# The order of the first group's start in an attention kernel: maxima, turned tile and weight rounding

**Profile.** The page is one execution under the profiler, slowest core; times in us unless marked ns, Lnnn a source line. Parts: engine busy times, 40 slices in busy tenths (PEclk is TensorE's granted clock), DMA queues, the critical chain, the costliest instruction groups (busy, mean ns, idle before and its releaser), DMA issues.

```text
span 335.1 us, 7118 instructions; the slowest of 8 cores (331.5 to 335.1 us)
## 1 busy us (share of the span) xinstructions
PE 324.1 (97%) x2262; PEld 267.7 (80%) x2265; DVE 244.4 (73%) x770; ACT 220.4 (66%) x570; POOL 193.8 (58%) x186
## 2 busy tenths in 40 slices
PE   7999999999999999999999999999999999999993
PEld 2768697897896987987978776888998777759992
DVE  2789888898888888888988538554276877545974
ACT  3468998978879779788789714744336888603320
POOL 0636078369779678788654721187757984302331
PEclk9999999999999999999999999988889999999987
DMA  7379321302211112012012114004352221000000
GB/s 191 106 208 312 112 68 33 115 5 80 65 35 34 33 35 68 1 35 65 6 33 65 35 33 157 1 2 126 101 168 63 65 72 55 4 0 2 2 0 31
DMA packets 11188, 21.98 MB, mean 66 GB/s; under 512 B 4112, under 2 KB 4752, under 8 KB 10768
## 3 DMA queue, kind: packets, MB, share of 16 engines
q1 hardware_dynamic: 11152, 21.53, 21.8%
HBM read 21.00 MB, written 0.52 MB: 64 GB/s over the span
## 4 chain that ended last, share of the span: by engine, by line
PE 84%; DVE 5%; issue 3%; ACT 2%; POOL 2%; DMA 2%; POOLq 0%; DVEq 0%; SPq 0%; ACTq 0%
PE bank L460 11%; PE bank L427 11%; PE bank L382 9%; PE bank L443 9%; PE bank L1206 6%; PE bank L469 5%; PE bank L1789 5%; PE bank L1230 4%; PE bank L1469 4%; PE bank L1482 3%; PE bank L408 3%; PE bank L136 2%; PE bank L1116 2%; PE bank L1504 2%; DMA a_o_t<-in_x_cols 2%
## 5 line engine op out<-in xcount | busy, mean ns | idle before, releaser
L629 ACT ACTIVATE a_probs<-bank,a_nmax 128x256 f32<-128x256 f32 (+3 forms) x128 | 67.0, 530 | 13.9 <-DVE a_nmax L763 12.8
L763 DVE CUSTOM_DVE_ANT_0 bank<-bank,mask_rows 128x256 f32<-128x256 f32 (+3 forms) x128 | 60.7, 506 | 5.4 <-PE bank L427 5.0
L427 PE MATMUL bank<-a_k_t,a_q_t 128*128 128x256 f32 (+2 forms) x256 | 60.5, 345 | 0.7 <-ACT a_probs L629 0.7
L930 POOL TENSOR_TENSOR a_qk<-a_q_cos,a_q_sin 128x320 f32<-128x320 f32 (+2 forms) x36 | 28.7, 797 | 43.1 <-DVE a_q_sin L738 43.1
L443 PE MATMUL bank<-ident,a_probs 128*128 128x128 f32 x320 | 47.2, 274 | 0.4 <-ACT a_probs L629 0.3
L443 PEld LDWEIGHTS bank<-ident,a_probs 128*128 128x128 f32 x320 | 37.5, 140 | 5.4 <-ACT a_probs L629 2.1
L637 ACT COPY a_probs_t<-bank 128x512 f32<-128x512 f32 x64 | 36.8, 589 | 7.2 <-PE bank L443 6.6
L427 PEld LDWEIGHTS bank<-a_k_t,a_q_t 128*128 128x128 f32 x256 | 38.3, 189 | 3.7 <-issue 3.0
L382 PE MATMUL bank<-a_w_qkv,x_t 128*128 128x384 f32 x192 | 39.3, 342 | 1.0 <-ACT x_t L667 1.0
L460 PE MATMUL bank<-a_probs_t,a_v 128*64 128x512 f32 (+3 forms) x256 | 38.0, 439 | 0.0
L382 PEld LDWEIGHTS bank<-a_w_qkv,x_t 128*128 128x128 f32 x192 | 32.5, 188 | 2.3 <-issue 1.5
(11 more groups left out here) (180 smaller groups left out, 697.6 us busy)
## 6 DMA issues: line engine op xcount, KB each, us to landing
a_spread<-a_by_row SPq DMA_DIRECT2D x32, 128.0 KB, 2.9
a_w_raw<-in_w_qkv SPq DMA_DIRECT2D x8, 384.0 KB, 3.9
w_raw<-in_w_experts SPq DMA_DIRECT2D x5, 512.0 KB, 3.5
a_ug_raw<-in_w_ug SPq DMA_DIRECT2D x8, 256.0 KB, 4.1
a_w_out<-in_w_o SPq DMA_DIRECT2D x1, 2048.0 KB, 13.5
raw_room<-in_w_experts SPq DMA_DIRECT2D x4, 512.0 KB, 4.2
down<-in_w_dp SPq DMA_DIRECT2D x1, 1024.0 KB, 6.7
raw_room<-in_w_qk SPq DMA_DIRECT2D x1, 1024.0 KB, 5.1
```

The lines of the kernel that those rows point to most:

```text
L427: mm = pe.matmul(s_bank[c][:, col:col + wide], q_t[:, h, t * P:(t + 1) * P], k_t[m][:, 0:wide], start=(m == 0 and (t, col) == tiles[0]), s ...
L629: e = act.activation(probs[:, h % 2, PROB_AT[t]:PROB_AT[t] + w], s_bank[c][:, col:col + w], ACT.Exp, bias=nmax[:, h % 2, t:t + 1], scale=- ...
L763: m = dve.tensor_tensor_reduce(at, at, mask_rows[:, T - (t + 1) * P:], -1.0, -MASKED, ALU.add, ALU.min, nmax[:, h % 2, t:t + 1])
L930: return pool.tensor_tensor(qk[:, t, lo:hi, :].rearrange("p h d -> p (h d)"), q_cos[:, ring, at], q_sin[:, ring, at], ALU.add)
```

**Old kernel.**

| what | value |
|---|---|
| median of 3 runs | 334.52 us (334.21 to 334.7) |
| the profiled execution's own time | 336.91 us |
| span of its slowest core (core 4) | 335.1 us |
| PE busy | 324.1 us, 97% |
| DVE busy | 244.4 us, 73% |
| ACT busy | 220.4 us, 66% |
| POOL busy | 193.8 us, 58% |
| chain that ended last, shares | PE 84%, DVE 5%, issue 3%, ACT 2%, POOL 2%, DMA 2% |
| copy of a turned tile on ScalarE (L637) | 589 ns mean |

**Computes.**

```python
q = (x @ Wq).reshape(B, T, HQ, DH).transpose(0, 2, 1, 3)
kv = (x @ Wkv).reshape(B, T, 2, HK, DH)
...
q = q * cos + _rotate_half(q) * sin
k = k * cos + _rotate_half(k) * sin
scores = jnp.einsum('bhqd,bhkd->bhqk', q, k) * scale
scores = jnp.where(causal, -jnp.inf, scores)
attn = jax.nn.softmax(scores.astype(jnp.float32), axis=-1).astype(x.dtype)
out = jnp.einsum('bhqk,bhkd->bhqd', attn, v)
...
x = _layernorm(x + _L0_attn_ref(x, L0_attn_Wq, L0_attn_Wkv, L0_attn_Wo), axis=-1)
```

**Patch.** On VectorE, the maxima of the first head's third chunk come ahead of the subtraction for the second head's queries and of the last late rotation. On ScalarE, the first turned tile of the first group is copied ahead of the rounding of the late heads, and the rounding of the third group's weights moves behind the copy of the first head's second turned tile. On GpSimd, the rest of those weights is taken after the next group's four additions.

```diff
@@ scalar @@
                     if i:
                         round_ug(i - 1)
                         round_wo(i - 1)
-                    else:
-                        round_qk(0, 2)
-                        round_weights(2)
                     if i:
                         take_pv(i - 1, 1)
                     take_turned(i, 0, 0)
+                    if i == 0:
+                        round_qk(0, 2)
                     exp(i, 1, 2)
...
                     exp(i, 1, 0)
                     take_turned(i, 0, 1)
+                    if i == 0:
+                        round_weights(2)
                     exp(i, 2, 2)
@@ vector @@
                 maxima(0, 0, 2)
-                rest_q(0, 1)
                 maxima(0, 0, 0)
-                take_late(3)
                 for i in range(G0):
                     maxima(i, 0, 1)
+                    if i == 0:
+                        rest_q(0, 1)
+                        take_late(3)
@@ gpsimd @@
                 for i in range(G0):
-                    if i == 0:
-                        rest_weights(2)
-                    else:
+                    if i:
                         normalise(i - 1, 0)
                     if i < LAST:
                         add_rotated(i + 1, 0)
...
                     if i < LAST:
                         for t in range(2, TT):
                             add_rotated(i + 1, t)
+                    if i == 0:
+                        rest_weights(2)
```

**Forecast.** At 18 to 34 us the chain of waits runs over ScalarE, TensorE and VectorE in turn, with little slack; afterwards TensorE leads to the end. 334.5 + 0.9 = 335.4 us, range 334.4 to 336.3 us.

**Effect.** Change in run time: +0.24%.

| | median | runs | ratio to before, 95% interval |
|---|---|---|---|
| before | 334.66 us | 10 | |
| after | 335.40 us | 10 | 1.0024 (1.0014 to 1.0034) |

The kernel became slower by 0.8 us (0.0024 of 334.66), 0.5 to 1.1 us by the interval.

What follows compares the result with a forecast made beforehand.

Steps and rivals of the forecast that it cites:

- The subtraction ends 1.26 us later, of which TensorE absorbs 0.38 us, so its scores come about 0.9 us late.: First group: VectorE's subtraction for the second head's queries ends near 20.6 us, not 19.34; about 0.9 us of delay remains.
- The subtraction costs 0.69 us.: VectorE, first group: the subtraction finishing the second head's queries, at 18.65 us before the change, takes 0.69 us.
- The first head's exponentials end 0.9 us earlier, and that brings nothing.: ScalarE, first group: exponentials end about 0.9 us earlier, but TensorE can't make the turned tile before near 23.4 us.
- On ScalarE, the turned tile and the late heads put the second head's exponentials at 25.2 us, against 24.4.: ScalarE, first group: 23.4 + 0.59 for the copy + 1.19 for late heads gives 25.2 us, against about 24.4 before.
- The weights' rounding falls into ScalarE's wait and GpSimd's part into idle time.: First group: the moved rounding falls in ScalarE's 0.77 us wait ahead of 27.99 us, costing little; GpSimd's part fills idle time.
- Nothing has room to win back the delay, so all 0.9 us reaches the end.: VectorE is on the chain again at 31.12 us, nothing before has room, then TensorE leads to the end: 0.9 us added.
- The strongest objection: ScalarE's roundings before 24 us bind; 0.83 us leaves the path, giving about 333.7 us; chance of faster by over 0.2%: 0.11.

**Why the prediction was right.**

The main cause of the slowdown is VectorE's new order. The subtraction that makes the second head's queries ready stands behind two more maxima, TensorE waits 0.77 us for it, and with VectorE's part of the change alone the kernel lost as much (ratio 1.0023) as with all of it (1.0024, 0.8 us). The forecast was 335.4 us and slower; 335.40 us was measured. That the two agree to the last digit is luck: the forecast added 0.9 us to 334.5, and measured was 0.8 us over a median of 334.66. Times of the kernel after are given here with 0.23 us added, so that the subtraction that finishes the first group's keys starts at 15.46 us in both. Step by step:

- *The subtraction ends 1.26 us later, of which TensorE absorbs 0.38 us, so its scores come about 0.9 us late.* The result is right, 0.89 us, by two errors of about 0.1 us that cancel. The subtraction was only 1.17 us later, as the maxima follow each other more closely than their durations say (the second started 0.65 us behind the first, which took 0.73). And only 0.28 us was absorbed, not 0.38, since the scores started 0.10 us behind the end of the subtraction and the forecast left nothing for that. The next projection (6 matmuls) started 0.89 us late too (21.16 against 20.27 us): it doesn't need this subtraction, but stayed behind the scores in TensorE's written order. The Trainium skill, in "PSUM — Partial Sum Buffer", section "Engine vs sequencer instructions", states that matmuls start and complete in program order; the trace agrees, with the projection directly behind the scores. With the subtraction behind only one more maximum, the scores came 0.38 us late; with it in its old place, on time.
- *The subtraction costs 0.69 us.* Right, 0.69 us before and after. The Trainium skill, in "VectorE: DVE Perf Modes", section "The TRN2 errata — SBUF-src ops pay a fixed extra latency per instruction", gives 691 ns for an fp32 tensor_tensor add of 512 elements; the trace's mean for this 64x512 subtraction, which reads one operand from PSUM, is 689 ns.
- *The first head's exponentials end 0.9 us earlier, and that brings nothing.* For the most part right. The last of them started 1.09 us earlier (20.12 against 21.21 us), but ScalarE then waited 2.48 us for the turned tile, which TensorE could make only behind the late scores, projection and transposes. But they did bring something: before, the turn itself had waited for them. It came 2.26 us behind the scores' start (21.98 - 19.72) and after the change 2.03 us (22.64 - 20.61), so 0.23 us of the 0.89 was won back. With ScalarE's and GpSimd's orders alone changed, where these exponentials are not earlier, it stayed at 2.27 us; with VectorE's alone it was 2.02 us.
- *On ScalarE, the turned tile and the late heads put the second head's exponentials at 25.2 us, against 24.4.* The kind was right, the size too high. They started at 24.98 us, 0.60 us late, not 0.8: the copy of the turned tile began at 23.28 us, not 23.4, and the rounding of the late heads began 0.48 us behind it, not 0.59. And this was not the cause: with ScalarE's and GpSimd's orders changed alone, the kernel took 334.15 us against 334.2.
- *The weights' rounding falls into ScalarE's wait and GpSimd's part into idle time.* Right. The rounding took the place of the wait of 0.77 us, and GpSimd's subtraction for the weights (1.83 us) now stands behind its last addition for the next group and ahead of 6.26 us of idle time. With ScalarE's and GpSimd's orders changed alone, the second group's transposes started only 0.09 us later than before.
- *Nothing has room to win back the delay, so all 0.9 us reaches the end.* This is the term that was mis-sized: 0.7 us left the first group, not 0.9. The 0.23 us above was won back, and 0.07 us was lost again where VectorE's subtractions for the third and fourth heads wait for ScalarE's rounding, now done behind the turned tile (the gap ahead of them is 0.11 us, before 0.04). From there on the delay stayed: 0.67 us at 33 us and 0.66 us at 169 us, on two cores whose starts and clocks agree. With VectorE's order alone changed, the mean span of the eight cores grew by 0.64 us, for 0.70 us lost in the first group.

The 0.7 us that the first group lost, counted at the second group's transposes, can be taken apart by the runs with one piece moved at a time: 0.09 us for ScalarE's and GpSimd's orders (of which the added wait of VectorE for ScalarE's rounding is the most, by the trace), 0.20 us more with the last rotation of the late heads (their last products with cos and sin) behind the third maxima, and 0.43 us more with the subtraction behind the maxima too. The middle piece was not in the forecast, which named the late transposes only as followers of the scores; they also wait for that rotation through GpSimd. In the full change GpSimd is done 0.56 us before these transposes start, so that this wait is hidden, since the scores come later still. The pieces do not add up in every order, either: VectorE's part alone gave 0.70 us, and ScalarE's part added 0.02 us to it.

The strongest objection, that ScalarE's roundings truly bind and 0.83 us would leave the path, fell with the run in which ScalarE's and GpSimd's orders alone were changed (334.15 against 334.2 us, interval of the ratio 0.9983 to 1.0006). The chain of waits did cross these roundings, but as soon as they were moved ScalarE waited instead, 0.76 us for the turned tile.

**What to carry to other kernels.**

Where engines hand work to each other in a start-up, order each engine by whom the result releases, not by kind: an instruction that frees another engine's next work goes ahead of those that only feed a queue with slack. A gain on one engine is worth something only if the engine in front of its next step is early too; here exponentials that ended early ran into a 2.48 us wait. And where one engine leads the rest of the kernel, as TensorE does here, a start-up delay can reach the end nearly whole: here the 0.67 us at 33 us were still 0.66 us at 169 us. So a small cost there is readable in one trace as the distance between two fixed instructions, to a few hundredths of a us, where of the total times ten or eleven runs left a cost of 0.2 us unclear.

**What the runs showed of the hardware.**

The wait that the change opened did not cost TensorE its clock. The windows view of the kernel after, for the gap and the stretch behind it (stretch, its length, busy time and instructions of PE, PEld, DVE, ACT and POOL, granted clock, DMA share, GB/s):

```profile
19.60:20.40 0.80, 0.04 (x2) 0.05 (x1) 0.77 (x2) 0.80 (x4) 0.00 (x0) 1.00 1.42 256
20.00:24.00 4.00, 3.62 (x25) 3.48 (x26) 3.26 (x14) 1.52 (x5) 1.26 (x2) 1.00 0.95 241
```

TensorE was busy 0.04 of 0.80 us, and the granted clock stayed at 1.00, the 2.4 GHz level, there and in the 4 us that followed. In these windows no price shows beyond the idle time itself.
